# Held-back loads in two steps, parts of the first layer moved, shorter early idle steps, and the last two gathered chunks in halves

### What is the reference?

```python
e = jnp.stack([tbl_f[ids[:, f]] for f in range(40)], axis=1)      # 2048 x 40 x 32
vi = e[:, _I_IDX, :]; vj = e[:, _J_IDX, :]                         # 780 pairs i < j
z = jnp.einsum('bke,kef,bkf->bk', vi, W, vj)                       # 2048 x 780
h = jnp.concatenate([z, dense_ctx], axis=1)
h = jnp.maximum(h @ W_top1 + b_top1, 0.0)                          # 796 -> 512
h = jnp.maximum(h @ W_top2 + b_top2, 0.0)                          # 512 -> 256
y = h @ W_top3                                                     # 256 -> 1
```

### What was edited?

1. The plain loads that wait for the second cold chunk are cut: w stages 3, 4, 5 and the first blocks of w1 go after the second gathered chunk as before; the rest of w1, the last w stages and the top layers' weights wait for the third gathered chunk.
2. The matmul parts of the first layer stand at other sets: the second share at one a set from 11 to 18 (before: two at 11 and 12, one at 13 to 16), the third at two in 19 and 20 and one in 21 to 24 (before: two in 19 to 22).
3. The idle addition ahead of gathers 11 to 16 has 80 columns and not 160.
4. Chunks 8 and 9 have two semaphores each: the first four gathers and the last four are waited for and turned separately. Set 16 (first with chunk 8) does its products in two halves of the samples: both groups' first halves, the second turn, both second halves.
5. Sets 20 and 21 (first with chunk 9) do the first halves of their four products, straight from PSUM; ACT copies the second halves of the transformed values from PSUM to free one-hot buffers; once the second half of chunk 9 is there, DVE multiplies those four halves in place in SBUF. The sums of these products come after set 22's transform, all four together.

```diff
-           ((11, 11), (12, 12), (13, 14), (15, 16)),
-           ((19, 19), (20, 20), (21, 21), (22, 22)))
+           ((11, 12), (13, 14), (15, 16), (17, 18)),
+           ((19, 19), (20, 20), (21, 22), (23, 24)))
...
+BY_HALVES = (CHUNKS - 2, CHUNKS - 1)
+HALF = TB // 2
+HALF_BLOCKS = BLOCKS // 2
+SPLIT_SET = FIRST_SET[CHUNKS - 2]
+KEPT_SETS = (FIRST_SET[CHUNKS - 1], FIRST_SET[CHUNKS - 1] + 1)
+FIRST_KEPT = 2 * KEPT_SETS[0]
+KEPT = range(FIRST_KEPT, FIRST_KEPT + 4)
...
-        if k:
+        if k == KEPT_SETS[1] + 1:
+            plan += [("z", g) for g in KEPT]
+        elif k and k != KEPT_SETS[1]:
             plan += [("z", 2 * k - 2), ("z", 2 * k - 1)]
...
             load_w(4)
+            load_w(5)
+
+            sp.wait_ge(gathered[2], 16 * BLOCKS)
             sp.dma_start(w1[:, EARLY_BLOCKS:, :], x["w1"][:, EARLY_BLOCKS:, :]).then_inc(w1_loaded[1], 16)
-            for st in range(5, len(STAGE_ENDS)):
+            for st in range(6, len(STAGE_ENDS)):
                 load_w(st)
...
-                        nc.gpsimd.tensor_tensor(idle_to[:, n % IDLE_SLOTS], idle[:, 0], idle[:, 1],
+                        cols = slice(0, IDLE_COLUMNS_BESIDE if i < COMPARED_UNTIL else IDLE_COLUMNS)
+                        nc.gpsimd.tensor_tensor(idle_to[:, n % IDLE_SLOTS, cols], idle[:, 0, cols], idle[:, 1, cols],
                                                 ALU.add).then_inc(idled, 1)
...
+            def keep_half(g):
+                act.wait_ge(t_ready, 2 * (g // 2) + 2)
+                nc.scalar.activation(product_home(g)[:, :, HALF:TB],
+                                     t_ps[g % T_SLOTS][:, :, :].rearrange("p b (h n) -> p (b h) n", n=TB)[:, :, HALF:TB],
+                                     ACT.Copy).then_inc(kept, 1)
...
+                elif kind == "t" and step[1] in KEPT_SETS:
+                    keep_half(2 * step[1] + 1)
+                    act.wait_ge(halves_made, 2 * step[1] - FIRST_KEPT + 1)
+                    keep_half(2 * step[1])
...
+            def split_set(k):
+
+                n = COLD_AT.index(right_of(2 * k))
+                dve.wait_ge(turned, turns_until(n) - 1)
+                dve.wait_ge(t_ready, 2 * k + 2)
+                for g in (2 * k, 2 * k + 1):
+                    half_product(g, 0, t_of(g))
+                turn_half(n, 1)
+                dve.wait_ge(turned, turns_until(n))
+                for g in (2 * k, 2 * k + 1):
+                    half_product(g, 1, t_of(g)).then_inc(prod_made, 1)
+
+            def kept_set(k):
+                n = COLD_AT.index(right_of(2 * k))
+                if k == KEPT_SETS[0]:
+                    dve.wait_ge(turned, turns_until(n) - 1)
+                dve.wait_ge(t_ready, 2 * k + 2)
+                half_product(2 * k, 0, t_of(2 * k)).then_inc(halves_made, 1)
+
+                dve.wait_ge(kept, 2 * k - FIRST_KEPT + 1)
+                half_product(2 * k + 1, 0, t_of(2 * k + 1)).then_inc(halves_made, 1)
+                if k == KEPT_SETS[1]:
+                    turn_half(n, 1)
+                    dve.wait_ge(turned, turns_until(n))
+                    for g in KEPT:
+                        if g % 2 == 0:
+                            dve.wait_ge(kept, g - FIRST_KEPT + 2)
+                        half_product(g, 1, product_home(g)).then_inc(prod_made, 1)
...
+                if k == KEPT_SETS[1]:
+
+                    pe.wait_ge(halves_made, 1)
+                    pe.wait_ge(kept, 2)
+                elif k == KEPT_SETS[1] + 1:
+                    pe.wait_ge(halves_made, 3)
+                    pe.wait_ge(kept, 4)
+                elif 2 * k + 1 >= T_SLOTS:
 
                     pe.wait_ge(prod_made, 2 * k + 2 - T_SLOTS)
```

More of the change, by code:

```diff
@@ L188 @@
 LATE_ON_ACT = min(j for j in range(FIRST_LOOKUPS, len(HOT_STEPS)) if ON_ACT[j])
+BY_HALVES = (CHUNKS - 2, CHUNKS - 1)
[5 more added lines that the diff above has]
+KEPT = range(FIRST_KEPT, FIRST_KEPT + 4)
+KEPT_ORDER = [FIRST_KEPT + n for n in (1, 0, 3, 2)]
 LOOKUPS_BESIDE = (6, 4, 2, 3, 3, 2)
@@ L216, in work @@
     for n, c in enumerate(COLD_AT):
-        before[FIRST_SET[c]].append(("turn", n))
+        if c in BY_HALVES:
+            before[FIRST_SET[c]].append(("turn_half", n, 0))
+        else:
+            before[FIRST_SET[c]].append(("turn", n))
     for n in range(PARTS):
@@ L258 @@
 IDLE_COLUMNS = 160
+COMPARED_UNTIL = 16
+IDLE_COLUMNS_BESIDE = 80
 def lookup_ahead_of(i):
@@ L387, in dlrm_tower_kernel @@
         gathered = [sem(f"gathered{c}") for c in range(COLD)]
+        gathered_late = {COLD_AT.index(c): sem(f"gathered_late{c}") for c in BY_HALVES}
         turned = sem("turned")
+        halves_made = sem("halves_made")
+        kept = sem("kept")
         w_loaded = [sem(f"w_loaded{st}") for st in range(len(STAGE_ENDS))]
@@ L434, in bank_of, with product_home, turns_until @@
             return aux_ps if place == "aux" else t_ps[place[0]][:, place[1], :]
+        def product_home(g):
+            return onehot[:, g - FIRST_KEPT] if g in KEPT else prod[:, g % PROD_SLOTS]
+        def turns_until(n):
+            return sum(1 + (c in BY_HALVES) for c in COLD_AT[:n + 1])
         def await_chunks(engine, chunks):
@@ L441, in await_chunks @@
                 else:
-                    engine.wait_ge(turned, COLD_AT.index(c) + 1)
+                    engine.wait_ge(turned, turns_until(COLD_AT.index(c)))
         def blocks_of(c):
@@ L513, in _ @@
                         bass.IndirectOffsetOnAxis(ap=row_of[:, c, j:j + 1], axis=0),
-                    ).then_inc(gathered[c], 16)
+                    ).then_inc(gathered_late[c] if c in gathered_late and j >= HALF_BLOCKS else gathered[c], 16)
             for n in range(1, PARTS):
@@ L636, in turn, with turn_half, half_product, t_of @@
                 nc.vector.transpose(et[:, COLD_AT[n], :], rows[:, n].rearrange("p j d -> p (j d)")).then_inc(turned, 1)
+            def turn_half(n, half):
+                dve.wait_ge((gathered, gathered_late)[half][n], 16 * HALF_BLOCKS)
+                blocks = slice(half * HALF_BLOCKS, (half + 1) * HALF_BLOCKS)
+                nc.vector.transpose(et[:, COLD_AT[n], half * HALF:(half + 1) * HALF],
+                                    rows[:, n, blocks].rearrange("p j d -> p (j d)")).then_inc(turned, 1)
+            def half_product(g, half, t):
+                samples = slice(half * HALF, (half + 1) * HALF)
+                rights = et[:, right_of(g):right_of(g) + 1, samples]
+                return nc.vector.tensor_tensor(product_home(g)[:, :, samples], t[:, :, samples],
+                                               rights.to_broadcast([P, PER, HALF]), ALU.mult)
+            def t_of(g):
+                return t_ps[g % T_SLOTS][:, :, :].rearrange("p b (h n) -> p (b h) n", n=TB)
+            def split_set(k):
[23 more added lines that the diff above has]
+                        half_product(g, 1, product_home(g)).then_inc(prod_made, 1)
             def products(g):
@@ L675, in _ @@
                     turn(step[1])
+                elif kind == "turn_half":
+                    turn_half(*step[1:])
+                elif kind == "t" and step[1] == SPLIT_SET:
+                    split_set(step[1])
+                elif kind == "t" and step[1] in KEPT_SETS:
+                    kept_set(step[1])
                 elif kind == "t":
@@ L718, in transform @@
                 await_chunks(pe, range(NEWEST_LEFT[k - 1] + 1 if k else 0, NEWEST_LEFT[k] + 1))
-                if 2 * k + 1 >= T_SLOTS:
+                if k == KEPT_SETS[1]:
[5 more added lines that the diff above has]
+                elif 2 * k + 1 >= T_SLOTS:
                     pe.wait_ge(prod_made, 2 * k + 2 - T_SLOTS)
@@ L741, in sum_products @@
                 run = RUN_OF[g]
-                if g % 2 or g >= NG - 2:
+                if g % 2 or g in KEPT or g >= NG - 2:
                     pe.wait_ge(prod_made, g + 1)
@@ L753, in sum_products @@
                         last = nc.tensor.matmul(z_ps[tile * DIM:(tile + 1) * DIM, :], pick[:, SLOT[g], :],
-                                                prod[:, g % PROD_SLOTS, 2 * v:2 * v + 2, :],
+                                                product_home(g)[:, 2 * v:2 * v + 2, :],
                                                 start=(g // 2 == FIRST_OF[run] // 2), stop=(g // 2 == LAST_OF[run] // 2),
@@ L759, in sum_products @@
                         last = nc.tensor.matmul(z_ps[u * DIM:(u + 1) * DIM, 0:TB], pick[:, SLOT[g], :],
-                                                prod[:, g % PROD_SLOTS, u, :], start=(g == FIRST_OF[run]),
+                                                product_home(g)[:, u, :], start=(g == FIRST_OF[run]),
                                                 stop=(g == LAST_OF[run]), tile_position=(0, u * DIM))
```

### Where does the old version spend its time?

How to read it: one execution, slowest core, us unless ns; L and a number is a source line. 1 busy time by engine, 2 the same in 40 slices (tenths; PEclk the granted TensorE clock), 3 DMA queues, 4 the chain that set the end, 5 groups by cost and what they waited for, 6 DMA issues and landing times.

```text
span 114.5 us, 2802 instructions; the slowest of 8 cores (112.6 to 114.5 us)
## 1 busy us (share of the span) xinstructions
PE 99.2 (87%) x1062; PEld 52.4 (46%) x1062; DVE 83.7 (73%) x97; ACT 37.4 (33%) x55; POOL 76.0 (66%) x99
## 2 busy tenths in 40 slices
PE   2968993999899999999889989958899499899991
PEld 2632671655445443444344544414456265445860
DVE  3169998299999997868888687868872987763510
ACT  2239991980879932111121101010201112001510
POOL 1376456889898989888988988898899802200000
PEclk9999999999999999999999999999999999999999
DMA  0598994010016699999300001001100000000000
GB/s 13 152 275 197 321 354 134 8 20 6 13 19 160 101 250 284 276 329 363 84 17 11 6 11 17 6 11 11 11 12 11 0 6 0 0 0 0 0 6 0
DMA packets 4908, 10.01 MB, mean 87 GB/s; under 512 B 1804, under 2 KB 2716, under 8 KB 4768
## 3 DMA queue, kind: packets, MB, share of 16 engines
q1 hardware_dynamic: 3184, 9.02, 26.2%
q0 software_dynamic: 1536, 0.79, 5.1%
q10 hardware_dynamic: 176, 0.03, 0.2%
HBM read 9.83 MB, written 0.00 MB: 86 GB/s over the span
## 4 chain that ended last, share of the span: by engine, by line
POOL 49%; PE 28%; issue 11%; DMA 5%; DVE 4%; ACT 0%; POOLq 0%; DVEq 0%; ACTq 0%; SPq 0%
POOL rows L511 32%; POOL idle_to L509 17%; PE aux_ps L707 5%; PE t_ps L707 4%; PE z_ps L759 4%; PE t_ps L734 4%; DMA first_ids_sb<-in_first_ids 3%; PE t_ps L847 3%; PE t_ps L783 3%; DVE prod L648 2%; DMA rows<-in_tables,row_of 2%; PE aux_ps L776 2%; PE t_ps L730 1%; PE t_ps L795 1%; PE aux_ps L783 1%
## 5 line engine op out<-in xcount | busy, mean ns | idle before, releaser
L648 DVE TENSOR_TENSOR prod<-t_ps,et 128x1024 f32<-128x1024 f32 x50 | 58.9, 1219 | 13.3 <-PE t_ps L734 12.1
L511 POOL DMA_INDIRECT rows<-in_tables,row_of x48 | 48.7, 1014 | 15.2 <-issue 7.2
L734 PE MATMUL t_ps<-et,w 32*128 32x256 f32 x360 | 26.5, 402 | 5.5 <-DVE prod L648 4.8
L734 PEld LDWEIGHTS t_ps<-et,w 32*128 32x128 f32 x360 | 16.4, 184 | 16.3 <-issue 16.0
L509 POOL TENSOR_TENSOR idle_to<-idle 128x160 f32<-128x160 f32 x38 | 21.1, 556 | 0.7
L624 DVE TENSOR_SCALAR onehot<-hot_ids_sb,numbers_sb 128x1024 f32<-128x1024 int16 (+1 forms) x25 | 17.7, 766 | 0.2 <-issue 0.2
L753 PE MATMUL z_ps<-prod,pick_sb 128*32 128x512 f32 x128 | 17.3, 603 | 0.0
L707 PE MATMUL aux_ps<-onehot,hot_rows 128*32 128x256 f32 x212 | 14.4, 381 | 0.7 <-ACT onehot L560 0.6
L554 ACT ACTIVATE onehot<-hot_ids_sb,numbers_sb 128x1024 f32<-128x1024 int16 x11 | 12.5, 1139 | 0.6 <-PE aux_ps L707 0.6
L776 PE MATMUL aux_ps<-z,w_sb 128*128 128x256 f32 x40 | 12.4, 415 | 0.0
L568 ACT ACTIVATE h_part<-aux_ps 128x256 f32<-128x256 f32 x8 | 3.1, 384 | 27.9 <-PE aux_ps L776 27.9
(11 more groups left out here) (45 smaller groups left out, 47.4 us busy)
## 6 DMA issues: line engine op xcount, KB each, us to landing
w_sb<-in_w SPq DMA_DIRECT2D x1, 1536.0 KB
hot_rows<-in_hot SPq DMA_DIRECT2D x2, 640.0 KB
hot_rows<-in_hot SPq DMA_DIRECT2D x2, 512.0 KB
rows<-in_tables,row_of POOLq DMA_INDIRECT x48
w<-in_pairs SPq DMA_DIRECT2D x1, 704.0 KB
w<-in_pairs SPq DMA_DIRECT2D x2, 320.0 KB
w<-in_pairs SPq DMA_DIRECT2D x1, 576.0 KB
hot_ids_sb<-in_hot_ids SPq DMA_DIRECT2D x2, 256.0 KB
```

Of the source, the lines that this page charges most:

```text
L511: nc.gpsimd.indirect_dma_start(rows[:, c, j, :], None, x["tables"], bass.IndirectOffsetOnAxis(ap=row_of[:, c, j:j + 1], axis=0),).then_inc ...
L648: nc.vector.tensor_tensor(prod[:, g % PROD_SLOTS].rearrange("p (b h) n -> p b (h n)", h=size), t_ps[g % T_SLOTS][:, :, :].rearrange("p b ( ...
L734: last = nc.tensor.matmul(to, w[from_, at, :], et[from_, chunk[1], :], start=True, stop=True, tile_position=(n * DIM, 0))
```

### What were the times without the change?

| | before |
|---|---|
| median of 3 runs | 117.08 us (116.82 to 117.79) |
| the profiled execution | 116.43 us |
| its span, slowest core | 114.5 us (cores 112.6 to 114.5) |
| PE busy | 99.2 us (87%) |
| DVE busy | 83.7 us (73%) |
| ACT busy | 37.4 us (33%) |
| POOL busy | 76.0 us (66%) |
| chain that ended last | POOL 49%, PE 28%, issue 11%, DMA 5%, DVE 4% |

### Faster or slower?

Slower: a run takes 2.0% more time than it did.

The kernel became slower: 119.81 us median against 117.28 us, a ratio of 1.020 with a 95% interval of 1.010 to 1.030. The forecast was 114.0 us.

The account below looks back on a forecast made before the run. The prediction held that from set 9 on the DVE-PE loop over the PSUM slots, not a full engine, sets the pace. Gains of 1.9 and 3.05 us less 0.6, 0.6 and 0.5 made 3.2, some 3.0 expected: 114.0 us, range 112.4 to 116.0.

Parts of the forecast that it names:

- the sum itself: Whole change: 1.9 + 3.05 - 0.6 - 0.6 - 0.5 = 3.2 us gained, of which some 3.0 us was expected.
- The short idle steps: Six idle additions of 556 ns cut in half: 1.5 us if length goes by columns, only moving gathers ahead of faster sets.
- Halves give back both waits: Chunks 8 and 9: DVE works through waits of 1.00 and 2.05 us, up to 3.05 us, less two costs of some 0.6 us.
- no engine is full from set 9 on: From set 9 on: sets run at the pace of the loop from DVE's products over PSUM slots to PE's next transform.
- the 3.14 us of a set with two parts: Sets with two parts start 3.14 us apart, those without 2.66; a second part costs 0.48 us, a first fits PE's slack.
- The 0.6 us for ACT's copies: Sets 20 and 21: ACT's copies stand in the loop twice, costing some 0.6 us beyond what DVE does meanwhile.
- Parts one a set: Sets 11, 12, 21 and 22 get one part and not two: 4 x 0.48 = 1.9 us gained.
- A cost of 0.5 us for the last part beside set 24: A part beside set 24 puts about 0.5 us before the last sums.
- The way to the other side: Sets 20 to 22 wait for ACT's copies, half products and late sums; PE stalls 3 us and the time is 117.5 us.

### Why was the prediction wrong?

The change was slower by 2.0% (119.81 us against 117.28 us) and not faster by 3 us, for two parts of it of which the prediction had counted one as helpful and the other not at all. The main cause on the slowest core is the shorter idle additions ahead of six gathers, which alone made the kernel before 2.9 us slower; the second is the plain loads in two steps, which alone made it 1.6% slower. Either is enough to lose, so that with the loads put back alone the changed kernel took 121.8 us, with the idle additions put back alone 119.6 us, and with both put back 116.45 us. What is left then, halves and moved parts, gave 0.4% and not the 3 us forecast, so the sum itself had failed as well.

- **The short idle steps, "1.5 us, that only moves the gathers, and helps".** This step failed, and it is the main cause on the slowest core. The size was about right: from the eleventh gather to the last it took 62.5 to 62.6 us on cores 0 to 3, against 63.6 to 64.3 us before, and with these steps alone cores 0 to 3 ended 1.5 us sooner. But with six gathers some 1.6 us apart, PE on some of cores 4 to 7 issued its matmuls in groups of three to five with pauses of 0.6 us, from 22 to as late as 34 us, and those cores turned their second gathered chunk up to 10 us late. Of the 7.9 us that the slowest core was behind there, some 5 us belong to the pauses: core 6 of the same execution, which started as late and has none, turned that chunk at 38.2 us and not at 43.2. The rest goes with the late start, which no run explains. The kernel before with nothing but these steps shortened took 119.87 us against 116.96 us; with two short steps in the place of each long one, the pauses were gone and the ratio was 1.004 (0.998 to 1.010). What links the gathers to the pauses is not shown. The prediction asked what an earlier gather does for DVE, and not what it does to the other engines while it is issued.
- **The loads in two steps.** The sum had no term for them: a missed step. Holding w1 and the last weights until the third gathered chunk has landed puts these bytes beside the fourth one, chunk 7: from 56 to 62 us the DMA engines moved 204 GB/s on core 0 where they had moved 14 before, and from the issue of its last gather to its turn went 4.5 to 5.8 us and not 2.5 (on core 7, itself late by then, 9.7 us). DVE had come there ahead of time and waited 2.2 us on core 3 and 2.9 us on core 0, PE idled 2.3 and 3.1 us, and on core 0 the granted clock then stood at 0.50 for 4 us. The kernel before with this part alone: ratio 1.016 (1.005 to 1.027). The Trainium skill, "DMA: Bandwidth & Descriptors", section "Queues, rings and completion order", says that each DMA engine serves its queues in turn, a whole packet at a time; the longer landings beside the loads are in line with that, though no run here tells it from other ways of sharing. For the clock, the Trainium skill's "TensorE: Matmul & The Clock Gate", section "HAM oscillation — how this bites in real kernels", describes matmuls that start cold after a wait for a DMA. Core 0 agrees (idle 3.06 us, then 1.2 GHz). Core 1, idle for 2.53 us, and core 2, idle for 3.54 us, came back at the full clock and fell to half some 1.5 us later, and cores 3 and 4, idle for 2.32 and 2.61 us, kept it.
- **Halves give back both waits, 3.05 us, at a cost of 1.2 us.** The single waits did vanish, but the time did not follow, and the step that failed is taking DVE's idle time as the gain: PE had little idle time to give. Around chunk 8, from set 15's products to set 17's, core 3 took 6.65 us before and 6.50 us after: the wait of 1.00 us turned into a new one of 0.85 us for PE's next transform, since set 16 gives its first PSUM slot back only after the second half of its first group, behind both first halves and a turn. Around chunk 9, from set 19's products to set 24's, it took 17.3 us before and 16.5 us after, moved parts included. In the kernel before, PE was idle for 1.68 us of that wait and then full up to set 23's sums. First PE on core 3 before, then DVE and PE on core 3 after:

```profile
90.67 1.15 PE L734 MATMUL t_ps<-et,w 32*128 32x256 f32 x16 [1.68 <-DVE prod L648]
```
```profile
82.17 2.35 DVE L738 TENSOR_TENSOR prod<-t_ps,et 128x1024 f32<-128x1024 f32 x2 [0.35 <-PE t_ps L837]
85.31 1.38 DVE L693 TENSOR_TENSOR onehot<-t_ps,et 128x512 f32<-128x512 f32 x2 [0.56 <-PE t_ps L837]
88.45 1.38 DVE L693 TENSOR_TENSOR onehot<-t_ps,et 128x512 f32<-128x512 f32 x2 [1.76 <-PE t_ps L837]
...
90.22 2.50 DVE L693 TENSOR_TENSOR onehot<-onehot,et 128x512 f32<-128x512 f32 x4 [0.17 <-DVE et L687]
92.63 2.35 DVE L738 TENSOR_TENSOR prod<-t_ps,et 128x1024 f32<-128x1024 f32 x2
```
```profile
84.00 1.15 PE L837 MATMUL t_ps<-et,w 32*128 32x256 f32 x16
85.08 1.07 PE L862 MATMUL z_ps<-prod,pick_sb 128*32 128x256 f32 x16
86.08 1.13 PE L879 MATMUL aux_ps<-z,w_sb 128*128 128x256 f32 x4
87.14 1.15 PE L837 MATMUL t_ps<-et,w 32*128 32x256 f32 x16
...
90.03 1.15 PE L837 MATMUL t_ps<-et,w 32*128 32x256 f32 x16 [1.12 <-ACT onehot L608]
```

  DVE no longer waits 2.05 us for the chunk but 0.56 and 1.76 us for the transforms of sets 20 and 21. These come no sooner because PE has no pause there: a transform, the sums and the four matmuls of two parts fill 3.14 us, from 84.00 to 87.14. The prediction held that no engine is full from set 9 on and took the 3.14 us of a set with two parts for the pace of the loop between DVE and PE; it is PE's own. The 0.6 us for ACT's copies was not the term that bound: set 20's copies end at 86.75 us, before PE is through with the parts ahead of set 21's transform.
- **Parts one a set, 1.9 us.** Right in kind, too large in what can be seen of it. From set 22's products to set 24's it took 6.45 us before (95.11 to 101.56) and 6.08 us after; with loads and idle steps as before, from set 12's products to set 15's core 0 took 8.75 us against 9.33. That makes 0.95 us where four second parts at 0.48 us had been counted; at set 11 the next products wait for chunk 7 in any case, and set 21's share can't be told from that of the halves. With loads and idle steps as before, parts and halves together brought cores 0 to 3 from first product to set 24's products in 77.5 to 77.7 us, against 79.4 to 79.8 us: 2 us where 3.7 had been expected.
- **A cost of 0.5 us for the last part beside set 24.** Right: from set 24's products to the end of the span, core 3 took 12.9 us before and 13.4 us after.
- **The way to the other side** was named as a stall of PE for 3 us behind ACT's copies and late sums in sets 20 to 22. PE does stand idle for 1.12 us behind a copy, ahead of set 22's transform, but DVE is at the second halves then and goes on to set 22's products (92.63 us) without a wait. Parts and halves without the other two parts of the change are not slower (0.996, 0.991 to 1.000).

### What carries over to other kernels?

A load that is moved away from one sensitive transfer lands beside the next: look up who waits for a DMA in the stretch that it moves to, and with how much slack. An idle step that paces one engine may protect another, and the page of one core doesn't show it: take such a pace away only with the spans of all cores at hand, since the slowest of eight is the time. And a wait that is worked through is a gain only as far as the engine behind it has idle time in the same stretch: here PE had 1.68 us of the 2.05, and then ran full at 3.14 us a set.

### What did the runs show of the hardware?

- PE can be held up in its issue without any wait that the profile names and at a granted clock of 1.00, when indirect gathers follow one another every 1.56 to 1.69 us on average: groups of mostly three to five matmuls, 0.77 us apart, while on the worst core of each of the three kernels DVE began a product 2.6 to 5.0 us after the transform that it read (0.75 us on a core without pauses). It showed on 8 of 24 cores with that pace, only among cores 4 to 7, and on none of 40 cores with 1.72 us or more. What couples the two was not tried, and why only these cores is open.
- A gather of 128 rows was turned 2.4 to 2.8 us after its issue where the DMA engines were quiet, and 3.6 to 6.0 us after it beside plain loads (the last gather of chunk 7, cores 0 to 3 of three traces each).
- PE's granted clock fell to half on core 0 during an idle time of 3.06 us, on cores 1 and 2 some 1.5 us after idle times of 2.53 and 3.54 us had ended, and on core 6 0.6 us after one of 2.19 us (ahead of 19.67 us). It stayed at full on cores 3 and 4 after 2.32 and 2.61 us. All are of the one traced execution of the changed kernel.
